# One more product on zeros and five more passes in the head of an eight-core two-layer interaction kernel

## The edit

`WARM_UP` goes from 3 to 4: a fourth 128x128 by 128x512 float32 product of zeros runs ahead of the selections. Behind the five selections, five more one-pass products of the first selection's kind (64 rows of x0, 512 columns) are written to the same bank as the zeros, `out1[:, 0]`; nothing reads them, and layer 1 of chunk 0 opens that bank anew. They wait for nothing. No other engine's program changes.

```diff
-WARM_UP = 3
+WARM_UP = 4
+BETWEEN = 5
...
                 for j in range(4):
                     nc.tensor.matmul(p_ps[:, j], picks_r[:, 1 + j], x0_r, start=True, stop=True).then_inc(q0_picked, 1)
 
+            def keep_busy():
+
+                for _ in range(BETWEEN):
+                    nc.tensor.matmul(out1[:, 0], picks_r[:, 1], x0_r, start=True, stop=True)
+
...
             for _ in range(WARM_UP):
                 nc.tensor.matmul(out1[:, 0], r1[:, 0:P], r1[:], start=True, stop=True)
             pick_head_fields()
+            keep_busy()
             head_layer0(0, range(0, 4)).then_inc(group_done, 1)
```

## The computation

```python
def _cin_forward(inputs, Ws, bs):
    x0 = inputs                      # (1024, 32, 64)
    h = inputs
    finals = []
    for i in range(2):
        z = jnp.einsum('bhd,bmd->bhmd', h, x0).reshape(batch, H * M, dim)
        out = jnp.einsum('bcd,oc->bod', z, Ws[i]) + bs[i][None, :, None]
        out = jax.nn.relu(out)
        if i != 1:
            h = out[:, :64, :]
            finals.append(out[:, 64:, :])
        else:
            finals.append(out)
    return jnp.sum(jnp.concatenate(finals, axis=1), axis=-1)
```

## The kernel as it stood

| what | value |
|---|---|
| time, median of three runs | 284.12 us (283.09 to 284.35) |
| the profiled execution's own time | 282.68 us |
| its span on the slowest core (core 3) | 280.9 us |
| spans of cores 2, 3, 4, 5; mean granted TensorE clock | 280.8, 280.9, 280.6, 280.8 us; 0.89 |
| spans of cores 0, 1, 6, 7; mean granted TensorE clock | 263.6, 262.8, 263.4, 263.1 us; 1.0 |
| busy on core 3: TensorE, VectorE, ScalarE, GpSimd | 275.0, 232.5, 236.3, 233.9 us |
| TensorE's share of the chain that ended last | 87% |

### One profiled run, no edit

One profiled execution on the slowest core, in us unless ns is written; L12 is line 12 of the kernel. 1 busy time (PEld: TensorE's weight loads), 2 busy tenths in 40 slices (PEclk: granted clock), 3 DMA queues, 4 the chain that ended last, 5 costly groups with the idle time before them and its releaser, 6 DMA issues.

```text
span 280.9 us, 3089 instructions; the slowest of 8 cores (262.8 to 280.9 us)
## 1 busy us (share of the span) xinstructions
PE 275.0 (98%) x911; PEld 187.1 (67%) x911; DVE 232.5 (83%) x205; ACT 236.3 (84%) x486; POOL 233.9 (83%) x84
## 2 busy tenths in 40 slices
PE   7999999999999999999999999999999999999995
PEld 2455576675867758677586875858585767767772
DVE  2589877787988879878898888999999999997960
ACT  2769988888898978989699896999989999989830
POOL 1455999969798796987969878899999999998990
PEclk9988888888888888888888888999999999999999
DMA  6997075380753807447083571927475473324000
GB/s 156 318 303 206 22 155 183 74 232 30 163 175 81 229 29 171 167 99 232 11 195 138 120 213 32 208 101 172 169 159 177 107 226 85 71 63 96 0 0 9
DMA packets 12593, 37.76 MB, mean 134 GB/s; under 512 B 1440, under 2 KB 2016, under 8 KB 10784
## 3 DMA queue, kind: packets, MB, share of 16 engines
q1 hardware_dynamic: 12272, 37.20, 49.6%
q10 hardware_dynamic: 224, 0.23, 0.4%
q0 software_dynamic: 80, 0.13, 0.3%
HBM read 21.73 MB, written 0.10 MB: 78 GB/s over the span
## 4 chain that ended last, share of the span: by engine, by line
PE 87%; ACT 7%; DVE 3%; issue 2%; ACTq 0%; DVEq 0%
PE out L599 25%; PE out L586 15%; PE out L585 15%; PE out L618 15%; PE out L621 3%; PE out L604 3%; PE out L605 3%; PE out L529 3%; ACT zh L288 2%; PE out L632 2%; ACT out L306 2%; DVE z L457 2%; PE out L628 1%; ACT zh L291 1%; ACT r L324 1%
## 5 line engine op out<-in xcount | busy, mean ns | idle before, releaser
L393 POOL TENSOR_TENSOR zl<-z,zh 128x1536 fp32r<-128x1536 f32 (+2 forms) x70 | 223.4, 3210 | 29.1 <-ACT zh L288 27.8
L457 DVE TENSOR_TENSOR z<-p_ps,q_sb 128x1536 f32<-128x1536 f32 (+1 forms) x63 | 121.7, 1933 | 24.5 <-PE out L599 19.1
L288 ACT ACTIVATE zh<-z 128x1536 fp32r<-128x1536 f32 (+2 forms) x70 | 95.3, 1370 | 16.8 <-DVE z L457 16.5
L585 PE MATMUL out<-zh,w1h 128*128 128x512 f32 x185 | 77.4, 418 | 0.0
L586 PE MATMUL out<-zh,w1l 128*128 128x512 f32 x185 | 76.9, 416 | 0.0
L618 PE MATMUL out<-zl,w1h 128*128 128x512 f32 x185 | 66.0, 466 | 0.0
L599 PE MATMUL out<-z,w0f 128*128 128x512 f32 x98 | 50.5, 662 | 0.0
L618 PEld LDWEIGHTS out<-zl,w1h 128*128 128x128 f32 x185 | 37.9, 205 | 18.2 <-issue 11.2
L585 PEld LDWEIGHTS out<-zh,w1h 128*128 128x128 f32 x185 | 37.9, 205 | 9.5 <-issue 1.5
L586 PEld LDWEIGHTS out<-zh,w1l 128*128 128x128 f32 x185 | 37.8, 204 | 8.5 <-issue 0.3
L306 ACT ACTIVATE out<-out,small_sb 64x64 f32<-64x64 f32 x128 | 35.2, 275 | 0.4
(11 more groups left out here) (62 smaller groups left out, 208.2 us busy)
## 6 DMA issues: line engine op xcount, KB each, us to landing
q_sb<-spread SPq DMA_DIRECT2D x14, 1280.0 KB, 9.6
p_sb<-h SPq DMA_DIRECT2D x60, 256.0 KB, 4.3
w1f<-w SPq DMA_DIRECT2D x4, 256.0 KB, 8.8
q_sb<-spread SPq DMA_DIRECT2D x1, 768.0 KB, 7.3
q_sb<-spread SPq DMA_DIRECT2D x1, 512.0 KB, 8.3
p_sb<-w SPq DMA_DIRECT2D x2, 128.0 KB, 5.7
p_sb<-w SPq DMA_DIRECT2D x1, 256.0 KB, 6.0
p_sb<-picks ACTq DMA_DIRECT2D x1, 160.0 KB, 3.1
```

What stands on the lines that cost most here:

```text
L288: nc.scalar.activation(zh[:, slot(item), some], z[:, slot(item), some], ACT.Copy).then_inc(zh_ready, 1)
L393: nc.gpsimd.tensor_tensor(zl[:, slot(item), some], z[:, slot(item), some], zh[:, slot(item), some].bitcast(F32), ALU.subtract).then_inc(zl ...
L457: nc.vector.tensor_tensor(z[:, slot(item), 0:n], p.unsqueeze(1).to_broadcast([P, n, N]), q[:, 0:n], ALU.mult).then_inc(z_ready, 1)
L585: nc.tensor.matmul(bank(item), wh[j], zh[:, slot(item), j], start=opens(item, j), stop=False)
```

## On the chip

The kernel needs nearly the same time, 0.36% more.

The kernel after took 284.17 us (median of 20 executions, 283.6 to 284.34), the kernel before 283.19 us over as many (282.63 to 284.35, and one of 291.34); the ratio is 1.0036, 95% interval 1.002 to 1.0053: slower by 1.0 us. The profiled execution is one of 283.62 us with a span of 281.8 us on core 1 (cores 0 to 3: 281.4, 281.8, 281.7, 280.8 us at a mean granted clock, a share of full speed, of 0.893; cores 4 to 7: 263.0 to 263.8 us at 1.00). Before, cores 2 to 5 had the low clock. So core 1 of after is compared with core 3 of before: the slowest core of each, both with a low-clock stretch. Both profiled executions took 0.5 to 0.6 us less than the median of their kernel.

The account below looks back on a forecast made before the run. TensorE was taken to set the pace on the cores that end last, with nothing giving the head's lag back at low clock. The sum was 284.1 + 1.2 = 285.3 us, range 282.5 to 287.5.

Parts of the forecast that it names:

- A cost of 1.2 us in the head: Ahead of layer 0: its start comes 1.2 to 1.4 us later, worth 1.1 to 1.3 us at the end.
- the fourth product's term of 0.9 us: Ahead of the selections: two float32 records at full clock move selections, ScalarE's copy and VectorE's products back by about 0.9 us.
- The five passes: Behind the selections: they take 1.1 to 1.3 us, about 0.8 us hidden, and 0.3 to 0.5 us pushes layer 0.
- If the clock falls and rises as before: Main case: granted clock falls to 0.81 at about 13 us, rises at 173 us; the time is 285.3 us.
- The way to the other side: Another load in the head makes the low clock go away or end much earlier: about 268 us with all cores at 1.00.

## Looking back

### Why the prediction was right and where it missed

**The main cause.** TensorE works its program in order (the first selection started at 7.46 us behind four products of zeros and at 19.35 us behind eighteen, on core 1 of each), and on every core with the low clock the span is the start of layer 0 plus a constant, 271.7 to 272.0 us in both profiles. The change starts layer 0 later: 9.99 us against 9.10 us on the slowest cores, and the spans are 281.8 and 280.9 us, both 0.9 us apart; the medians of 20 executions are 1.0 us apart. Nothing gives the lag back, since TensorE is busy without a break from layer 0 to the rise of the clock (164.67 of 164.67 us). With the fourth product of zeros alone the kernel took 0.70 us more than before (ratio 1.0028, interval 1.0015 to 1.0041), and with the five passes alone 0.27 us more by the median of six executions, without an interval; the sum is close to the 1.0 us. On the cores that kept full clock a lag of 1.8 us lengthened the span by only 0.2 us, but they end 17 to 18 us earlier and set no time.

**Direction and range: right; the size: a fifth too large, on a base that was too high.** A cost of 1.2 us in the head that nothing gives back was forecast; the measured one is 1.0 us, a ratio of 1.0036. The measured 284.17 us lies in the range of 282.5 to 287.5 us. The 285.3 us stood on a base of 284.12 us from three executions, and twenty gave 283.19 us; that is 0.9 us of the 1.1 us that the time is off.

**The chances: too little committed.** The largest chance, 0.41, was on "within 0.5%", and only 0.35 on "slower by over 0.5%". The ratio is within it, but its interval of 1.002 to 1.0053 leaves 1 out: a small slowdown clear of noise, where the head's arithmetic already gave the sign and its size was known to be near the bound.

**The step that failed: the fourth product's term of 0.9 us was mis-sized.** It was taken as two float32 records at full clock, by which everything behind moves back. The kernel with it alone was 0.70 us slower by the medians, and between the two slowest cores it moved VectorE's first product by 0.37 us. The weight loads say why it isn't a fixed figure: TensorE starts at half speed (a load every 0.85 us) and goes to full speed (every 0.43 us) somewhere between about 4.7 us and the selections, at 6.9 us or later, differently from core to core. Where the rise comes late, the longer run of zeros meets part of it, and the selections then run at full speed (first pass 0.50 us instead of 0.71 us). A sum from one core's records has this draw in it.

**The five passes: the mechanism right, the size at the top of its term.** It was forecast that TensorE's wait for VectorE hides part of them and that the rest, 0.3 to 0.5 us, pushes layer 0. The distance from VectorE's first product to layer 0 grew from 0.84 to 1.36 us, 0.52 us. With two passes it stayed 0.84 us and the time did not change (ratio 0.9997): the wait for VectorE hides the first ones. With the five passes alone the median rose by only 0.27 us; among the executions with six low-clock cores it was 0.5 us.

**"If the clock falls and rises as before": read against the wrong clock.** The prediction tied the fall at 13 us and the rise at 173 us to the start of the span, and so discounted a lag of 1.2 to 1.4 us to 1.1 to 1.3 us (by its own 117 records to 133 it would be 1.1 to 1.2 us). The low stretch moved instead: 13.07 to 173.47 us became 14.04 to 174.66 us, each time some 4.0 us behind layer 0's start and 160.4 to 160.6 us long. With fifteen more products of zeros ahead it went from 25.1 to 185.4 us. The discount is nil.

**The way to the other side was real, but out of this change's reach.** A head with another load that does away with the low clock was named, at 268 us. With sixty passes on x0's rows in place of five, and three products of zeros, the clock stayed at 1.00 on all eight cores and the kernel took 277.49 us against 283.51 us, ratio 0.9787, though layer 0 started 13 us later. With zeros of about the same length instead it took 295.3 us, with the low clock back. Five passes alone left the low clock on 4.75 of 8 cores on average, where the same chip had 7.1 for the kernel before, 6.7 with the fourth product alone and 7.5 with two passes. The number itself differs from chip to chip (5.1 for the kernel before on the chip of the last runs), so that this is a hint and not shown. It buys little either way, since one core at the low clock sets the time (a span of 281 us against 263 us). The prediction gave this way a chance but had no row to size it with.

**What stays open.** Why sixty passes keep the clock up. The kernels with sixty passes and with zeros differ in the data, in the kind of product (one-pass on 64 rows against plain float32 on 128), in a 0.58 us pause before layer 0, which only the zeros had, and in the place. By the place VectorE, ScalarE and GpSimd were idle in the first 4 us of layer 0 with sixty passes (0.00 us busy each) and busy with zeros (2.78, 3.34 and 0.50 us), and the clock fell at the end of that stretch. The pause alone isn't it, since the kernel after has none and its clock falls. Data, kind and place were not told apart, nor was a number between five and sixty tried.

### What to carry to other kernels

Before costing an addition at the head of an in-order engine, find the event that its following work starts at, and see whether span less that event is a constant over the cores that end last. If it is, and the engine has no pause behind it, each microsecond there is a microsecond at the end, and only what fits in an existing wait (here two passes in 0.58 us) is free. Where the engine does pause later, as on the cores at full clock here, the lag can be lost in the pauses (0.2 us of 1.8 us was left).

Where the slowest core sets the time, a remedy that spares only some of the cores is worth little (here 4.75 low cores on average instead of 7.1, and 283.14 us against 282.87 us), and the step to all may be worth far more than it costs (277.46 us). So read the granted clock of every core in every execution, and try a large dose next to the small one. And an experiment that swaps one load for another can move other engines' work as well, as the zeros did here: before the data are called the cause, look at what every engine does at the moment that matters.

### What the runs showed of the hardware

- The low clock of 0.81 had nearly the same length in every kernel that showed it: 159.7 to 162.8 us on all 34 low-clock cores of the six traces that have any, after which 1.00 came back while TensorE's load went on (34.73 us busy of the 35 us from 210 us on, on core 1 after the change). In the profile before, two cores of each die had it (2, 3, 4 and 5) and two kept 1.00, and it ended at 173 us with over 100 us of the same work to come.
- It strikes cores in neighbouring pairs (0 and 1, 2 and 3, 4 and 5, 6 and 7): in each execution for which the cores' clocks are recorded, both cores of a pair had a mean clock under 0.97 or neither. The two cores of a pair fall together, within 0.21 us of each other by their own time, though their layers 0 start up to 1.3 us apart (with the fourth product alone, cores 6 and 7: layer 0 at 10.00 and 8.70 us, fall at 13.90 and 14.11 us).
- Its fall comes with layer 0, not with the first use of TensorE: 3.6 to 4.3 us after layer 0 starts on the later core of the pair, in all 17 pairs with the low clock. On the slowest core it was 3.97 us before, 4.05 us after the change, and 3.75 us with eighteen products of zeros ahead, which ran at a granted 1.00 for 18 us. The 13.8 us of one-pass products on real rows ran at 1.00 as well, so that the zeros are not shown to be the reason for the 1.00 there.
- 13.8 us of one-pass products on real rows, 64 partitions deep, between the selections and the dense work came with 1.00 on all eight cores to the end in five executions of five (277.43 to 277.62 us), while the kernel before had 2 to 8 cores low in each of 27 on the same two chips. That kernel, 13 us longer in its head, was 6 us faster in all (277.49 us against 283.51 us).
